# Layer 2's rows by place: stored straight in DRAM rows of 384 words and read back skewed, in place of stored skewed and read straight

## What was changed

Before, a DRAM buffer for rel holds rows of 256 words. It is filled in layer 0 with zeros (left half) and the mask (right half). Each head stores its 128 words of every row at an offset that grows by one word from row to row (`skewed`), and reads the rows back from column 0 or 64 on (`straight`).

After, a row of that buffer has 384 words: 128 zeros, 128 words of the head, 128 words of BIG. Zeros and BIG are written once in layer 0 as two pieces; each head stores its 128 words at the same column of every row (`rows`), and the read starts one word earlier with every row (`by_distance`). The constants in the buffer come from two memsets, and no longer from the loaded mask. The band's DRAM buffer is no longer cleared; its stores and reads stay as they are.

```diff
--- before.py
+++ after.py
@@ -248,7 +248,7 @@
         place, pos, pos_all = m.sb("place", [KR, P]), m.sb("pos", [KR, S, H]), m.sb("pos_all", [HS, S])
 
         wnat1, wnat2 = m.sb("wnat1", [P, 2 * HID4P + HID4]), m.sb("wnat2", [P, 2 * HID4P + HID4])
-        cleared_rows = m.sb("cleared_rows", [P, kept.W])
+        beside = m.sb("beside", [P, 2 * P])
 
         wg1, wu1, wd1 = ffn_views(hT[0])
 
@@ -359,8 +359,9 @@
                 for dst, src in ups_weights:
                     sp.dma_start(dst, src).then_inc(ups_read, 16)
                 for slot in range(kept.SLOTS):
-                    for dram in (kept.rel_dram, kept.band_dram):
-                        sp.dma_start(kept.straight(dram, slot), cleared_rows[:, :].unsqueeze(1).to_broadcast([P, NT, kept.W])).then_inc(cleared, 16)
+                    for n, at in enumerate((0, 2 * P)):
+                        one = beside[:, n * P:(n + 1) * P].unsqueeze(1).to_broadcast([P, NT, P])
+                        sp.dma_start(kept.rows(slot)[:, :, at:at + P], one).then_inc(cleared, 16)
                 for s in range(B):
                     sp.wait_ge(*ln_made.at(s, 1))
                     sp.dma_start(ln_rows(s), ln[:, s % 2, :, :]).then_inc(ln_sent[s % 2], 16)
@@ -383,14 +384,10 @@
                 pool.wait_ge(pool_set, 2)
                 pool.memset(ones_col[:, :], 1.0).then_inc(q4_set.sem, 1)
                 pool.memset(q4.half_step[:, :], 0x1FFFFF).then_inc(q4_set.sem, 1)
-                pool.memset(cleared_rows[:, :], 0.0).then_inc(q4_set.sem, 1)
+                pool.memset(beside[:, 0:P], 0.0).then_inc(q4_set.sem, 1)
                 for up in (upq[:, :, :, :], upk[:, :, :, :], upv[:, :, :]):
                     pool.memset(up, 0.0).then_inc(q4_set.sem, 1)
-
-                def mask_rows():
-                    pool.wait_ge(loaded, 16 * len(weights))
-                    pool.wait_ge(*q4_set.at(6))
-                    pool.tensor_copy(cleared_rows[:, P:2 * P], maskb[:, :]).then_inc(q4_set.sem, 1)
+                pool.memset(beside[:, P:2 * P], BIG).then_inc(q4_set.sem, 1)
 
                 def roots(i):
 
@@ -432,7 +429,6 @@
                         pool.tensor_tensor(rstd1[:, :], rstd1[:, :], half[:, :], ALU.pow).then_inc(rstd_own.sem, 1)
 
                 roots(0)
-                mask_rows()
                 for r in ROUNDS:
                     if 0 <= r - 2 < B - 1:
                         gate_and_add(r - 2)
@@ -1395,7 +1391,7 @@
         total_at = lambda n: n % NT * 32 + n // NT
         q_dram, k_dram = [nc.dram_tensor(f"c_{n}", (KR6, HN * S), BF16).ap() for n in ("q_terms", "k_terms")]
 
-        rel_dram, band_dram = kept.rel_dram, kept.band_dram
+        band_dram = kept.band_dram
 
         def windows():
 
@@ -1405,6 +1401,12 @@
 
             whole = straight(dram, h)
             return bass.AP(whole.tensor, whole.offset + 1, [[W + 1, P], [P * W, NT], [1, R]])
+
+        def by_distance(h, rows=slice(0, P), tiles=slice(0, NT), cols=slice(0, W)):
+
+            whole, pitch = kept.rows(h), kept.PITCH
+            return bass.AP(whole.tensor, whole.offset + P - 1 + rows.start * (pitch - 1) + tiles.start * P * pitch + cols.start,
+                           [[pitch - 1, rows.stop - rows.start], [P * pitch, tiles.stop - tiles.start], [1, cols.stop - cols.start]])
 
         loaded, first_loaded, places_loaded, pool_set, dve_set = [m.sem(n) for n in ("loaded", "first_loaded", "places_loaded", "pool_set", "dve_set")]
         spread, wide_spread = m.sem("spread"), m.sem("wide_spread")
@@ -1509,7 +1511,7 @@
                     if k >= SLOTS:
                         sp.wait_ge(*of_head(rel_read, k - SLOTS))
                     sp.wait_ge(*places_kept.at(k + 1))
-                    sp.dma_start(skewed(rel_dram, k), by_place[:, k % 2, :, :]).then_inc(rel_sent[k % SLOTS].sem, 16)
+                    sp.dma_start(kept.rows(k)[:, :, P:2 * P], by_place[:, k % 2, :, :]).then_inc(rel_sent[k % SLOTS].sem, 16)
 
                 def read_rel(h):
 
@@ -1518,10 +1520,10 @@
                         sp.wait_ge(*low_made.at(NT * (h - 2)))
                     if h < 3:
                         for tiles in (slice(0, NT // 2), slice(NT // 2, NT)):
-                            sp.dma_start(rel[:, h % 3, tiles, :], straight(rel_dram, h)[:, tiles, :]).then_inc(rel_read[h % SLOTS].sem, 16)
+                            sp.dma_start(rel[:, h % 3, tiles, :], by_distance(h, tiles=tiles)).then_inc(rel_read[h % SLOTS].sem, 16)
                     else:
                         for rows, cols in windows():
-                            sp.dma_start(rel[rows, h % 3, :, cols], straight(rel_dram, h)[rows, :, cols]).then_inc(rel_read[h % SLOTS].sem, 16)
+                            sp.dma_start(rel[rows, h % 3, :, cols], by_distance(h, rows=rows, cols=cols)).then_inc(rel_read[h % SLOTS].sem, 16)
 
                 def send_band(k):
 
@@ -2538,7 +2540,9 @@
         self.weff = self.gates[:, :, :].rearrange("p n t -> p (n t)")[:, 0:5 * P].rearrange("p (n d) -> p n d", n=5)
 
         self.SLOTS, self.W = 4, 2 * P
-        self.rel_dram, self.band_dram = [nc.dram_tensor(n, (self.SLOTS, NT * P * self.W), F32).ap() for n in ("rel_dram", "band_dram")]
+        self.PITCH = 3 * P
+        self.rel_dram = nc.dram_tensor("rel_dram", (self.SLOTS, NT * P * self.PITCH), F32).ap()
+        self.band_dram = nc.dram_tensor("band_dram", (self.SLOTS, NT * P * self.W), F32).ap()
 
         self.x_all = sb(early, "x_all", [P, B, NT, D])
         self.x_own = sb(early, "x_own", [P, NT, D])
@@ -2556,6 +2560,10 @@
 
     def straight(self, dram, slot):
         return dram[slot % self.SLOTS, :].rearrange("(t p c) -> p t c", t=NT, c=self.W)
+
+    def rows(self, slot):
+
+        return self.rel_dram[slot % self.SLOTS, :].rearrange("(t p c) -> p t c", t=NT, c=self.PITCH)
 
 
 def build(nc, w, result):
```

## What the kernel has to compute

```python
def _L2_attn_ref(x, w_attn, w_proj, embk, embv):
    # x is (8, 512, 128); q, k, v: (B, H, T, d); embk, embv: (128, d)
    idx = jnp.arange(T)
    rel = jnp.tril(idx[:, None] - idx[None, :])
    rk = embk[rel]
    rv = embv[rel]
    att = jnp.einsum('bhtd,bhsd->bhts', q, k) * scale + jnp.einsum('bhtd,tsd->bhts', q, rk)
    causal = idx[None, :] <= idx[:, None]
    att = jnp.where(causal[None, None], att, -jnp.inf)
    att = jax.nn.softmax(att, axis=-1)
    y = jnp.einsum('bhts,bhsd->bhtd', att, v) + jnp.einsum('bhts,tsd->bhtd', att, rv)
    y = y.transpose(0, 2, 1, 3).reshape(B, T, C)
    return y @ w_proj
```

## Where the time went without the edit

| what | value |
| --- | --- |
| time, median of 3 runs | 520.63 us (514.61 to 527.07) |
| the profiled execution's own time | 519.27 us |
| its span, slowest core (all cores) | 517.5 us (507.1 to 517.5) |
| TensorE busy, of the span | 429.9 us, 83% |
| VectorE, ScalarE, GpSimd busy | 62%, 51%, 15% |
| DMA, whole span | 51.63 MB, mean 100 GB/s |

### One profiled run, no edit

How to read it: one execution, slowest core, us unless ns; L and a number is a source line. 1 busy time by engine, 2 the same in 40 slices (tenths; PEclk the granted TensorE clock), 3 DMA queues, 4 the chain that set the end, 5 groups by cost and what they waited for, 6 DMA issues and landing times. The chain is left out here.

```text
span 517.5 us, 8586 instructions; the slowest of 8 cores (507.1 to 517.5 us)
## 1 busy us (share of the span) xinstructions
PE 429.9 (83%) x2962; PEld 305.3 (59%) x2962; DVE 320.8 (62%) x804; ACT 264.6 (51%) x663; POOL 76.9 (15%) x140
## 2 busy tenths in 40 slices
PE   3899999999999789876655268567896899999994
PEld 2466665777696579873534156345673467667643
DVE  2589889998846467827744438564834737774117
ACT  2465686767664656632325446464752531224770
POOL 2115233423131022208300000000001000000000
PEclk9999999999999899996776769786997999999999
DMA  5968300000000900002889998998868780000000
GB/s 132 236 146 228 119 23 20 9 13 22 22 20 23 260 25 1 1 0 66 153 137 155 174 201 180 209 195 178 203 140 272 233 158 5 1 1 6 0 1 22
DMA packets 66904, 51.63 MB, mean 100 GB/s; under 512 B 7271, under 2 KB 62619, under 8 KB 66715
## 3 DMA queue, kind: packets, MB, share of 16 engines
q1 hardware_dynamic: 65806, 50.29, 43.7%
q10 hardware_dynamic: 864, 0.79, 0.9%
q0 software_dynamic: 192, 0.01, 0.0%
HBM read 30.81 MB, written 20.19 MB: 99 GB/s over the span
## 5 line engine op out<-in xcount | busy, mean ns | idle before, releaser
L1763 ACT ACTIVATE c_prob<-c_pS,c_low 128x128 f32<-128x128 f32 (+1 forms) x64 | 34.5, 540 | 30.4 <-DVE c_low L1667 30.2
L2261 ACT ACTIVATE d_hid<-d_pX 128x512 f32<-128x512 f32 x32 | 18.9, 598 | 44.7 <-PE d_pX L2331 44.7
L1667 DVE CUSTOM_DVE_ANT_0 c_pS<-c_pS,c_rel 128x128 f32<-128x128 f32 (+1 forms) x32 | 11.6, 371 | 45.9 <-PE c_pS L1872 36.1
L1878 PE MATMUL c_pT<-c_ident,c_prob 128*128 128x128 f32 x160 | 32.5, 307 | 2.4 <-ACT c_probT L1770 1.5
L1896 PE MATMUL c_pT<-c_ident,c_band 128*128 128x128 f32 x64 | 12.3, 324 | 26.1 <-DMA c_band<-band_dram 25.1
L2331 PE MATMUL d_pX<-d_xnT,wup 128*128 128x512 f32 x64 | 31.7, 608 | 1.2 <-ACT d_hid L2261 1.2
L2342 PE MATMUL d_pX<-d_wdown,d_hid 128*128 128x128 f32 x224 | 29.6, 279 | 0.0
L1025 PE MATMUL a_pG<-a_projected,a_wg 128*128 128x512 f32 x48 | 25.7, 618 | 3.5 <-DVE a_act_in L535 3.5
L2342 PEld LDWEIGHTS d_pX<-d_wdown,d_hid 128*128 128x128 f32 x224 | 27.0, 192 | 1.9 <-issue 1.0
L1896 PEld LDWEIGHTS c_pT<-c_ident,c_band 128*128 128x128 f32 x64 | 8.0, 160 | 30.1 <-DMA c_band<-band_dram 28.6
L1872 PE MATMUL c_pS<-k_terms,q_terms 128*128 128x128 bf16 (+1 forms) x64 | 21.6, 343 | 4.8 <-ACT c_prob L1763 4.6
(11 more groups left out here) (450 smaller groups left out, 1161.0 us busy)
## 6 DMA issues: line engine op xcount, KB each, us to landing
band_dram<-c_prob SPq DMA_DIRECT2D x32, 192.0 KB, 5.3
c_rel<-rel_dram SPq DMA_DIRECT2D x26, 192.0 KB, 6.2
rel_dram<-c_by_place SPq DMA_DIRECT2D x16, 256.0 KB, 8.3
c_band<-band_dram SPq DMA_DIRECT2D x16, 256.0 KB, 6.0
x_all<-x SPq DMA_DIRECT2D x8, 256.0 KB, 5.6
rel_dram<-a_cleared_rows SPq DMA_DIRECT2D x4, 512.0 KB, 7.5
band_dram<-a_cleared_rows SPq DMA_DIRECT2D x4, 512.0 KB, 8.1
ln_rows<-a_ln SPq DMA_DIRECT2D x8, 256.0 KB, 2.4
```

Source lines behind the costliest of these rows:

```text
L1763: act.activation(prob[:, h % 3, at_prob(n):at_prob(n) + k_of(n)], pS[:, n % SB, 0:k_of(n)], ACT.Exp, bias=low[:, n:n + 1], scale=-1.0, acc ...
L1878: last = pe.transpose(pT[:, bank_of["item", n], u * P:(u + 1) * P], prob[:, n // NT % 3, at_prob(n) + u * P:at_prob(n) + (u + 1) * P], ide ...
```

## Measured

Faster: a run takes 3.1% less time than it did.

The kernel after takes 504.84 us (median of 6 runs, 501.74 to 536.47) where the kernel before took 521.1 (median of 6). The ratio of the two is 0.9687, 95% interval 0.9643 to 0.9731: 3.1% faster. The profiled execution took 501.96 us with a span of 500.2 us, where the one before took 519.27 with 517.5. (Medians here are over all runs; ratios, and times named as undisturbed, leave out the runs in which the cores of one die ran at a lower clock than the others, or which took over 1.5% longer than the fastest of their kernel.)

What follows compares the result with a forecast made beforehand. DMA was taken to set the pace in layer 2's attention. Saving 1.5 us a head over 16 heads gave 24 us at most; 15 us were taken off 520.6, giving 505.5 us, range 493 to 520.

Steps and rivals of the forecast that it cites:

- The stage is bound by DMA: Layer 2's attention: DMA sets the pace, with TensorE waiting 25.1 us for the band and VectorE 5.7 us for rel.
- The price of a skewed packet: Layer 2's store of rel: a packet costs about 87 ns and may fall to about 40, for 512 packets a head.
- The skewed reads: Layer 2's reads of rel, skewed by the change: they may cost a little more.
- The way to a slower kernel: Layer 2: skewed reads cost 12 ns more for 1024 packets a head, no store gain: 0.8 us a head, 533 us; slower 0.06.
- The saving per head in mid-stage: Middle of layer 2: a head loses 1.5 us of DMA, from 7.1 to 5.6 us, above the 4.7 that compute allows.
- The first heads: Start of layer 2's attention: these heads wait for the terms' transfers too, a reason to take off less than 24 us.
- the full 24 us: Layer 2: the most the change could save, 1.5 us a head over 16 heads.
- The clearing in layer 0: Layer 0: the smaller clearing lies beside the path and gains nothing.

## Review

### Why the prediction was right, and what it mis-sized

The kernel went from 521.1 to 504.84 us, ratio 0.9687 with an interval of 0.9643 to 0.9731. Forecast were 505.5 us, a range of 493 to 520, and a gain of over 2% at 0.62.

**The main cause is the start of the stores.** Each head stores 512 pieces of 512 bytes. Before, each began one word further along than the one of the row above, so seven in eight began off a multiple of 32 bytes, counted from the start of the buffer. With the new layout kept and that store moved by one word, the undisturbed runs took 529.9 us (median); moved by 16 words they took 507.3 on the same chip. The two differ in nothing but the place where the stores begin, and that is about 23 us, more than the whole gain. With the store one word off, a packet of the queue took 54.6 ns in the mean of the 8 cores, with 16 words 42.4. As only a quarter of the packets of a head are these stores, one of them took about 4 x 12.2 = 49 ns more (an estimate, which puts the whole difference on them).

**The stage is bound by DMA: right.** Before, the packets filled 98.8% of the 16 engines' time in the middle of layer 2, and TensorE waited 25.1 us for the band; after, it is 90.2%, and the wait is 17.3 us. Layer 3 took 134.3 and 134.5 us, so all of the gain is in layer 2.

**The price of a skewed packet: right, on an assumption that held.** The forecast set the mean packet while these stores ran (51.5 ns) against the mean packet near the end of the layer (39.6 ns), put the whole difference of 12 ns on the stores, and so had 87 ns for one of their packets, 47 more than for another. The two stretches differ in more than the stores: in the second the reads of rel have ended as well, and the engines are at 70%. That the stores alone made the difference was assumed, and the runs bear it out: after, with the reads there and 90% of the engines' time filled, the mean packet took 40.9 ns, and the two runs that differ only in where the store begins gave 49 ns more. In the mean of the 8 cores the packet fell from 49.7 to 40.1 ns, which makes 38 ns for a store's packet, somewhat less than the 47.

**The skewed reads: right that they are nearly free.** Read straight, with the layout of after, the undisturbed runs took 502.6 and 505.5 us against 501.7 to 505.5 with the skew, and a packet 39.8 ns against 40.1. The way to a slower kernel, by dearer reads, did not come. It was also priced too high: it counted 12 ns for each of 1024 packets a head, but the 384 KB of rel are 512 packets of 768 bytes. The other 512 reads are the band's, and these were skewed before as well. At 12 ns for 512 packets it would have been 0.4 us a head and about 527 us, not 533. The Trainium skill, "DMA: Bandwidth & Descriptors", section "How a descriptor splits into AXI transactions", states that a transfer which does not start at a multiple of 256 bytes fetches from the boundary below and pays for the unused bytes. By that the skewed reads should have cost more; no price of it shows in these runs, which would not resolve a few nanoseconds a read.

**The saving per head in mid-stage: mis-sized.** The forecast had 7.1 us a head fall by 1.5 to 5.6. In the mean of the 8 cores the pace went from 6.9 to 6.0 us, 0.9 less, and on the slowest cores from 7.2 to 6.3. Two things are missing from the 1.5. The packets became cheaper by 9.6 ns and not by 12. And the forecast turned all of the saved packet time into kernel time, while the packets' share of the engines' time fell from 100 to 93% in the mean of the cores (98.8 to 90.2% on the slowest). What holds a head once the stores are cheap was not tested. The queue's waits for ScalarE's copy of the places, which start each turn's burst of transfers, do not show it, because they were there before and were longer. Here is the slowest core, from 302 to 360 us before and from 290 to 341 us after:

```profile
SPq L1511 <- ACT c_by_place L1732: 25.1, 8, 4.1
```

```profile
SPq L1513 <- ACT c_by_place L1734: 19.0, 9, 3.6
```

In the kernel after, the pace goes with TensorE's clock: the four cores with a granted clock of 0.97 to 1.00 between 290 and 341 us took 5.7 to 6.0 us a head, the four with 0.90 to 0.93 took 6.05 to 6.3. Which of the two leads is not shown.

**The first heads: undervalued.** They were named as a reason to take less than the full 24 us, as they also wait for the transfers of the query and key terms. But the stores of rows run beside those transfers: from the first store of rows to the first store of the band it was 27.1 us before and 19.5 after. The start of the stores explains that too, since this part took 26.9 us with the store one word off and 19.8 with 16 words, in the mean of the 8 cores. These 7.6 us and the 11.2 of the heads behind them make 18.7 us on the slowest cores; in the mean of the 8 it is 5.8 and 11.5, 17.3 us.

So the mechanism was right, and that the time came out within 1 us of the forecast is partly luck. The 24 us were cut to 15 by judgement, without a sum; the smaller gain a head was made up by the larger one at the start.

**The clearing in layer 0: no gain, as forecast, but something open.** Taken out of the kernel before, it made that kernel 1.1% slower (1.0053 to 1.0164), with dearer packets in layer 2, 52.9 against 49.7 ns. Put back into the kernel after, it moved nothing that two undisturbed runs (498.2 and 502.9 us) can show. Why a buffer that was not cleared 200 us earlier costs layer 2 time is not settled. It works against the gain, not for it.

### What to carry to other kernels

Where a skew has to be made by the addresses of a round trip through DRAM, put it on the read and let every store begin at a multiple of 32 bytes, even if the rows get wider (here 384 words for 256 in a row). To price one kind of transfer in a full queue, compare the mean time of a packet between two stretches, and name what else differs between them, since all of the difference lands on the one you price. Then ask separately whether the engines stay full once it is cheaper. Here they did not, and of 1.5 us forecast for a head 0.9 came.

### What the runs showed of the hardware

- A 512-byte store to DRAM that begins 4 bytes off took about 49 ns more than one at a multiple of 64 bytes (an estimate from mean packets of 54.6 and 42.4 ns, a quarter of them these stores). At multiples of 32 and 64 bytes the mean packet took 40.7 and 42.4 ns, against 40.1 at 512: no price that these runs resolve. The Trainium skill, "DMA: Bandwidth & Descriptors", section "Specifications", names 512 bytes as the length below which a transfer is read, modified and written. All of these stores have 512 bytes, and their place alone made the difference; whether the mechanism is the same one, no run here shows.
- Reads of 768 bytes that begin at any word cost no more than aligned ones, as far as these runs resolve it (mean packets of 40.1 and 39.8 ns).
- The dearer store slowed its neighbours. The stores of the band, which no edit touched, landed in 5.3 us before and 3.8 after, and in 6.0 with the store of rows one word off against 4.6 with 16 words.
- TensorE's granted clock in the middle of the stage rose from 0.79 to 0.91 on the slowest cores as its waits became shorter (0.86 to 0.95 in the mean of the 8). That came beside the shorter waits: 416 matmuls had 41.35 us of busy time before, 436 had 39.90 after.
